# Expert part of a transformer kernel: another order of selection rounds, other places for f2 and y1, an earlier mask load

### What is the reference?

```python
x = _layernorm(x + attn(x, ...))            # y1 below
grouped = x.reshape(16, 128, 16, 1024)
logits = einsum('...btd,des->...btes', grouped, controller) + tie
perm = (logits == max(logits, axis=-3, keepdims=True))
sel = einsum('...btd,...btes->...besd', grouped, perm)
inner = relu(einsum('...besd,desf->...besf', sel, f1) + bias)
inter = einsum('...besf,esfd->...besd', inner, f2)
out = einsum('...besd,...btes->...btd', inter, perm)
x = _layernorm(x + out)
```

### What was edited?

The rounds go through (block, half) in another order, so that the first half of the tokens is done with after round 5. Rows 4 to 15 of YR then receive twelve of the 32 f2 slices, and the y1 rows are read back from DRAM into a new buffer YL while the pairs run. SE has its expert slot as the outer index. f2 is loaded in pieces during rounds 5 to 7. The mask and permutation rows 0 are loaded in the rounds, the BD buffers are cleared and built in rounds 6 and 7, and pair 0's second products stand between the first products of round 7.

```diff
+RND = ((0, 0), (0, 1), (1, 1), (1, 0), (2, 0), (3, 0), (2, 1), (3, 1))
...
-    SE1 = sbt("SE1", [128, NKC, 16, 128], BF16)
+    SE1 = sbt("SE1", [128, 16, NKC, 128], BF16)
...
-    IB = [sbt("IB%d" % i, [128, D], BF16)[:, :] for i in range(12)]
+    YL = sbt("YL", [128, 12, D], BF16)
...
-    SE = [sbt("SE0", [128, NKC, 16, 128], BF16), SE1]
+    SE = [sbt("SE0", [128, 16, NKC, 128], BF16), SE1]
...
-    F2 = [F20] + [sbt("F2%d" % i, [128, 8, D], BF16) for i in (1, 2)]
+    F23 = sbt("F23", [128, 8, D], BF16)
+    IB = [sbt("IB%d" % i, [128, D], BF16)[:, :] for i in range(8)]
...
-    F2v = [F2[i][:, :, :] for i in range(3)] + [F1c0.rearrange("p (j d) -> p j d", d=D)]
+    F2J = ([F20[:, j, :] for j in range(8)] + [YR[:, 8 + j, :] for j in range(8)]
+           + [YR[:, 4 + j, :] for j in range(4)] + [F1c0[:, (4 + j) * D:(5 + j) * D] for j in range(4)]
+           + [F23[:, j, :] for j in range(8)])
...
+    IB += [F1c0[:, i * D:(i + 1) * D] for i in range(4)]
...
+    def yrow(tt):
+        return YL[:, tt - 4, :] if 4 <= tt < 16 else YR[:, tt, :]
...
-            blk = it // 2
+            blk = RND[it][0]
...
-            tt = (it % 2) * 16 + a
+            tt = RND[it][1] * 16 + a
...
-        for pr in range(8):
-            f1pair(7, pr)
...
+                e.wait_ge(S["d_f2%d" % (b // 2)], (16, 64, 32, 48)[b // 2])
+            if k == 5:
+                e.wait_ge(S["d_f23"], 48)
+            if k >= 8:
                 ibdone(e, (k - 3) // 8, (k - 3) % 8)
-            elif k == 2:
-                e.wait_ge(S["v_bia"], 16)
+                if k == 8:
+                    e.wait_ge(S["v_bia"], 16)
+            elif k >= 2:
+                ibdone(e, 0, k - 2)
...
+            if b < 4:
+                f1pair(7, 2 * b)
+                f1pair(7, 2 * b + 1)
...
+            if half == 0 and tt in (4, 8, 12):
+                e.wait_ge(S["d_xsl%d" % (tt // 4 % 2)], 16 * (NS // 2 + (2 if tt == 12 else 1)))
             e.tensor_tensor(outbuf(tt)[:, half * 512:(half + 1) * 512], PK[6 + half][:, :],
-                            YR[:, tt, half * 512:(half + 1) * 512], ALU.add).then_inc(S["v_oz"], 1)
+                            yrow(tt)[:, half * 512:(half + 1) * 512], ALU.add).then_inc(S["v_oz"], 1)
...
-        e.wait_ge(S["p_f1"], 64)
-        e.wait_ge(S["s_sel"], SELA)
         for b in range(8):
             ibev(0, b)
+            if b == 0:
+                bias(7, 0)
+            if b == 2:
+                bias(7, 1)
...
+        def bdhalf(p, par):
+            if par:
+                e.wait_ge(S["g_bh"], p + 1)
+            elif p > 0:
+                e.wait_ge(S["g_bd"], p)
+            e.tensor_copy(BD[p % 2][hs(par), :, par * 16:(par + 1) * 16],
+                          IN[hs(par), :, p * 16:(p + 1) * 16]).then_inc(S["g_bd" if par else "g_bh"], 1)
...
+                if it == 6 and a == 1:
+                    e.wait_ge(S["d_pm"], 16 * NT)
+                    e.wait_ge(S["v_pt"], NT)
+                    e.memset(BD[0], 0).then_inc(S["g_ms"], 1)
+                if it == 6 and a == 9:
+                    e.memset(BD[1], 0).then_inc(S["g_ms"], 1)
+                if it == 7 and a == 8:
+                    e.wait_ge(S["g_ms"], 2)
+                    e.wait_ge(S["v_inn"], 12)
+                if it == 7 and a in (8, 10, 12, 14):
+                    e.wait_ge(S["g_P"], it * 16 + a + 1)
+                    bdhalf((a - 8) // 4, (a - 8) // 2 % 2)
+                    e.wait_ge(S["g_bd" if a in (10, 14) else "g_bh"], (a - 8) // 4 + 1)
...
-        e.wait_ge(S["d_pm"], 16 * NT)
-        for i in range(2):
-            e.memset(BD[i], 0).then_inc(S["g_ms"], 1)
-        e.wait_ge(S["g_ms"], 2)
-        e.wait_ge(S["v_inn"], 14)
-        bdbuild(0)
-        e.wait_ge(S["g_bd"], 1)
-        bdbuild(1)
...
-        e.wait_ge(S["d_pm"], 16 * NT)
-        e.wait_ge(S["p_f1"], 4)
-        f2load(0)
-        e.wait_ge(S["p_f1"], 16)
-        f1load(2)
-        e.wait_ge(S["p_f1"], 32)
-        f1load(3)
-        e.wait_ge(S["p_f1"], 48)
-        f2load(3)
-        e.wait_ge(S["p_f1"], 56)
-        f2load(1)
-        f2load(2)
...
+        e.wait_ge(S["p_f1"], 4)
+        f2load(F20[:, :, :], 0, 0, 8, 0)
+        e.wait_ge(S["p_f1"], 16)
+        f1load(2)
+        e.wait_ge(S["d_pm"], 16 * NT)
+        e.wait_ge(S["v_pt"], NT)
+        e.wait_ge(S["p_f1"], 24)
         pxload(0)
-        e.wait_ge(S["g_P"], 100)
-        e.dma_start(out=MG, in_=dC["maskg"]).then_inc(S["d_rx"], 16)
+        e.wait_ge(S["p_f1"], 32)
+        f1load(3)
+        for i in range(6):
+            e.wait_ge(S["p_f1"], 40 + 2 * i)
+            if i == 0:
+                e.wait_ge(S["g_P"], 96)
+                e.dma_start(out=MG, in_=dC["maskg"]).then_inc(S["d_rx"], 16)
+                e.wait_ge(S["p_sel"], 96)
+            if i < 4:
+                f2load(YR[:, 8 + 2 * i:10 + 2 * i, :], 1, 2 * i, 2 * i + 2, 1)
+            else:
+                f2load(YR[:, 2 * i - 4:2 * i - 2, :], 2, 2 * i - 8, 2 * i - 6, 2)
+        e.wait_ge(S["p_f1"], 52)
+        f2load(F23[:, 0:4, :], 3, 0, 4, 3)
+        e.wait_ge(S["p_f1"], 54)
+        f2load(F23[:, 4:8, :], 3, 4, 8, 3)
+        e.wait_ge(S["p_f1"], 56)
+        f2load(F1c0[:, 4 * D:8 * D].rearrange("p (j d) -> p j d", d=D), 2, 4, 8, 3)
         e.wait_ge(S["p_f1"], 64)
         pxload(1)
-        pxload(2)
+
+        def ylload(q):
+            e.dma_start(out=YL[:, 4 * q - 4:4 * q, :],
+                        in_=y1d[q * TW:(q + 1) * TW, :].rearrange("(a p) d -> p a d", p=128)
+                        ).then_inc(S["d_xsl%d" % (q % 2)], 16)
+
         for tt in range(NS):
             if tt % 2 == 1 and tt // 2 + 3 < NPR:
                 e.wait_ge(S["p_sct"], 4 * (tt // 2 + 1))
                 pxload(tt // 2 + 3)
+            if tt == 0:
+                pxload(2)
+            if tt in (1, 3, 5):
+                ylload(tt // 2 + 1)
```

More of the change, by code:

```diff
@@ L605, in vib, with ibbank @@
         return b + 1 if p == 0 else 4 * p + 4 + b // 2 + 1
+    def ibbank(k):
+        return 2 * (k % 2) if k < 8 else 2 * (k % 3)
     def ibdone(e, p, b):
@@ L637, in f1pair @@
                                  F1[blk % 2][:, kc, (2 * pr + par) * 64:(2 * pr + par + 1) * 64],
-                                 SE[it % 2][:, kc, 2 * pr + par, :],
+                                 SE[it % 2][:, 2 * pr + par, kc, :],
                                  start=(kc == 0), stop=(kc == NKC - 1))
@@ L678, in f2blk @@
             if p == 0 and b % 2 == 0:
-                e.wait_ge(S["d_f2%d" % (b // 2)], 16)
-            if k >= 3:
+                e.wait_ge(S["d_f2%d" % (b // 2)], (16, 64, 32, 48)[b // 2])
+            if k == 5:
+                e.wait_ge(S["d_f23"], 48)
+            if k >= 8:
                 ibdone(e, (k - 3) // 8, (k - 3) % 8)
-            elif k == 2:
-                e.wait_ge(S["v_bia"], 16)
+                if k == 8:
+                    e.wait_ge(S["v_bia"], 16)
+            elif k >= 2:
+                ibdone(e, 0, k - 2)
             elif k == 0:
@@ L688, in f2blk @@
                 for q in range(4):
-                    i = e.matmul(PK[2 * (k % 3) + half][q * 32:(q + 1) * 32, :], BD[p % 2][:, 4 * b + q, :],
-                                 F2v[b // 2][:, (4 * b + q) % 8, half * 512:(half + 1) * 512],
+                    i = e.matmul(PK[ibbank(k) + half][q * 32:(q + 1) * 32, :], BD[p % 2][:, 4 * b + q, :],
+                                 F2J[4 * b + q][:, half * 512:(half + 1) * 512],
                                  start=True, stop=True)
@@ L1028, in bias @@
         def bias(it, hb):
-            r0, g0 = (it // 2) * 8 + 4 * hb, (it % 2) * 128
+            r0, g0 = RND[it][0] * 8 + 4 * hb, RND[it][1] * 128
             e.wait_ge(S["p_f1"], it * 8 + 4 * hb + 4)
@@ L1049, in vector_C @@
                         e.wait_ge(S["p_f1"], (it - 1) * 8)
-                    e.tensor_copy(SE[it % 2][:, 0:4, :, a * 8:(a + 1) * 8],
+                    e.tensor_copy(SE[it % 2][:, :, 0:4, a * 8:(a + 1) * 8].rearrange("p e k g -> p k e g"),
                                   PK[(0, 2, 6)[n % 3]][:, :].rearrange("p (k e g) -> p k e g", e=16, g=8)
@@ L1063, in vector_C @@
         bias(6, 1)
-        bias(7, 0)
-        bias(7, 1)
         def ibev(p, b):
@@ L1069, in ibev @@
             e.wait_ge(S["p_f2"], k + 1)
+            if k == 0:
+                e.wait_ge(S["p_f1"], 56)
             if k >= IBR:
                 e.wait_ge(S["p_sct"], 4 * ((k - IBR) // 8 + 1))
-            e.tensor_copy(IB[k % IBR][:, 512:1024], PK[2 * (k % 3) + 1][:, :]).then_inc(S["v_ib"], 1)
+            e.tensor_copy(IB[k % IBR][:, 512:1024], PK[ibbank(k) + 1][:, :]).then_inc(S["v_ib"], 1)
         def outz(p, q):
@@ L1291, in scalar_C @@
                 for hb in ((1, 0) if a % 4 == 3 else (1,)):
-                    e.copy(SE[it % 2][:, 4 * hb:4 * hb + 4, :, a * 8:(a + 1) * 8],
+                    e.copy(SE[it % 2][:, :, 4 * hb:4 * hb + 4, a * 8:(a + 1) * 8].rearrange("p e k g -> p k e g"),
```

(35 more changed lines are left out.)

### Where does the old version spend its time?

How to read it: one execution, slowest core, us unless ns; L and a number is a source line. 1 busy time by engine, 2 the same in 40 slices (tenths; PEclk the granted TensorE clock), 3 DMA queues, 4 the chain that set the end, 5 groups by cost and what they waited for, 6 DMA issues and landing times.

```text
span 2165.3 us, 43667 instructions; the slowest of 8 cores (2134.4 to 2165.3 us)
## 1 busy us (share of the span) xinstructions
PE 1982.1 (92%) x14624; PEld 963.3 (44%) x14624; DVE 1131.6 (52%) x2023; ACT 836.1 (39%) x1518; POOL 551.2 (25%) x743
## 2 busy tenths in 40 slices
PE   1899999999999949899999999999999998948897
PEld 0344444444444424444444444444444446832232
DVE  1567787777778755332333333332424226735666
ACT  1676666666666521202011120202020105735665
POOL 3233433433433441200001000000000013424554
PEclk9999999999999979999999999999999999978999
DMA  8911221221221269991706244010100044255654
GB/s 91 147 25 41 45 55 41 47 53 41 50 51 31 59 96 148 157 132 31 98 30 75 63 52 86 12 49 12 35 26 27 15 142 162 81 138 88 118 115 131
DMA packets 109174, 156.79 MB, mean 72 GB/s; under 512 B 19312, under 2 KB 60912, under 8 KB 107936
## 3 DMA queue, kind: packets, MB, share of 16 engines
q0 software_dynamic: 53424, 68.33, 23.4%
q1 hardware_dynamic: 55536, 85.68, 14.7%
HBM read 172.49 MB, written 59.24 MB: 107 GB/s over the span
## 4 chain that ended last, share of the span: by engine, by line
PE 72%; DMA 10%; issue 5%; DVE 5%; ACT 3%; POOL 2%; SPq 2%; DVEq 0%; ACTq 0%; POOLq 0%
PE PK L520 13%; PE PK L526 13%; PE PK L294 12%; PE PK L593 11%; PE PK L302 5%; PE PK L312 4%; PE PK L652 3%; DMA XSL<-xsd 3%; PE PK L707 2%; DMA W<-w 2%; DMA fbias<-fb 1%; PE PK L636 1%; DMA F<-pmd 1%; SPq L1633 1%; DVE BF L789 1%
## 5 line engine op out<-in xcount | busy, mean ns | idle before, releaser
L1263 ACT ACTIVATE SL<-PK 128x512 bf16<-128x512 f32 (+1 forms) x176 | 105.0, 597 | 781.0 <-PE PK L520 752.0
L946 DVE TENSOR_TENSOR UB<-SL,PK 128x512 bf16<-128x512 bf16 x168 | 115.5, 688 | 404.3 <-PE PK L526 403.5
L520 PE MATMUL PK<-H,W 128*128 128x512 bf16 x1344 | 319.4, 381 | 6.5 <-DMA xsd<-permreg 6.0
L526 PE MATMUL PK<-H,W 128*128 128x512 bf16 x1344 | 318.2, 380 | 0.0
L593 PE MATMUL PK<-W,UB 128*128 128x512 bf16 x1408 | 306.5, 379 | 5.9 <-DVE ZB L1006 3.9
L593 PEld LDWEIGHTS PK<-W,UB 128*128 128x128 bf16 x1408 | 137.2, 98 | 170.7 <-issue 6.9
L526 PEld LDWEIGHTS PK<-H,W 128*128 128x128 bf16 x1344 | 131.7, 98 | 159.5 <-issue 1.6
L520 PEld LDWEIGHTS PK<-H,W 128*128 128x128 bf16 x1344 | 128.1, 98 | 154.4 <-issue 11.7
L1404 POOL TENSOR_TENSOR QT<-QR,EQ 128x512 bf16<-128x512 bf16 x64 | 74.5, 1164 | 421.7 <-ACT EQ L1186 421.7
L294 PE MATMUL PK<-HT,WQ 128*128 128x512 bf16 x512 | 121.2, 379 | 2.3 <-ACT KR L1156 2.2
L302 PE MATMUL PK<-WV,HT 128*128 128x512 bf16 x512 | 123.2, 384 | 0.0
(11 more groups left out here) (157 smaller groups left out, 3114.0 us busy)
## 6 DMA issues: line engine op xcount, KB each, us to landing
W<-w POOLq DMA_DIRECT2D x10, 1024.0 KB, 56.7
y<-OU SPq DMA_DIRECT2D x18, 512.0 KB, 9.9
x2d<-permreg SPq DMA_DIRECT2D x32, 256.0 KB, 2.0
xsd<-permreg SPq DMA_DIRECT2D x32, 256.0 KB, 2.0
X2L<-x2d SPq DMA_DIRECT2D x32, 256.0 KB, 3.4
XSL<-xsd SPq DMA_DIRECT2D x32, 256.0 KB, 3.1
f1d<-f POOLq DMA_DIRECT2D x4, 2048.0 KB, 24.7
f2d<-f POOLq DMA_DIRECT2D x4, 2048.0 KB, 44.3
```

The source lines that it names most:

```text
L520: i = e.matmul(PK[b1][0:rows, :], W1[:, kc, mc * 128:mc * 128 + rows], H2[t % 2][:, kc, :], start=(kc == 0), stop=(kc == NKC - 1))
L526: i = e.matmul(PK[b2][0:rows, :], W2[:, kc, mc * 128:mc * 128 + rows], H2[t % 2][:, kc, :], start=(kc == 0), stop=(kc == NKC - 1))
L946: e.tensor_tensor(UB[:, mc, :], SL[k % 2][:, :], PK[b2][:, :], ALU.mult).then_inc(S["v_u"], 1)
L1263: e.activation(SL[k % 2][0:rows, :], PK[w12bank(t, mc)[0]][0:rows, :], AF.Silu).then_inc(S["s_silu"], 1)
```

### What were the times without the change?

| | |
|---|---|
| time, median of 3 runs | 2183.37 us (2155.18 to 2188.3) |
| profiled execution | 2166.86 us |
| its span, slowest core (7) | 2165.3 us |
| spans of the 8 cores | 2134.4 to 2165.3 us |
| PE busy | 1982.1 us (92%) |
| DVE, ACT, POOL busy | 52%, 39%, 25% |
| expert part | from about 1800 us to the end |
| scatter L707 on the chain that ended last, from 1780 us on | 11.5% |

### What happened to the run time?

The edit saved 0.60% of the run time.

The changed kernel took 2146.87 us in the median of 19 runs. The kernel before took 2165.01 us over its 19 runs (2160.14 us over 27 runs beside four of the experiments, 2157.02 us over 13 beside the other two). The ratio is 0.9940, 95% interval 0.9921 to 0.9958: about 13 us faster. Some executions of either kernel run slower, with one or both dies at a lower granted clock, and every ratio here is taken from the others. The 2183.37 us from which the prediction started was the median of three runs from 2155.18 to 2188.3 us, so gains are compared by the ratio and not by differences from it.

The account below looks back on a forecast made before the run. The prediction took the expert part to be bound by pair 0's scatter waiting for a late mask load. Its terms, -27 - 2 + 8 + 1 = -20 us from 2183.37 us, gave 2163 us, range 2135 to 2182.

Parts of the forecast that it names:

- -27 for the gap: Before pair 0's scatter in the expert part: scatter starts from about 1922 instead of 1949.3 us, removing 27 us.
- -2 for the clock: TensorE in the gap before the scatter: the lower clock (0.69, then 0.89) goes with the gap, some 2 us saved.
- +8 for the y1 reads: First pairs: three 1 MB reads of 5.7 us each, two ahead of outputs that free a buffer, add 8 us.
- +1 for GpSimd: Last selection rounds: GpSimd's memsets and BD copies may hold up selection by 1 us.
- a mask that lands late: Before pair 0's scatter: mask load, reached late behind f2 and first permutation rows, lands at 1944.9; scatter starts at 1949.3 us.
- the last first product at 1911.5 us: Start of the gap before the scatter: only pair 0's second products remain, 11.48 us of work in 37 us.
- The last 3 MB of f2: Before the changed kernel's scatter: issued about 1901 to 1908, they take 16.5 us and release the scatter, from about 1922 us.
- The slow first pairs: Start of the pairs: 332 matmuls in 52 us against 380 in 47, about 11 us lost, not removed by the change.
- The strongest way to no gain: Rounds and pairs: f1 block 3 and last f2 delayed until 1935, y1 reads cost full 17 us, permutation loads late; 2190 us.

### Why was the prediction right about the direction and too high by a half?

Main cause. The scatter brings the expert outputs back to their tokens and needs permutation rows that GpSimd has multiplied by a mask. In the kernel before, the eight loads of pair 0's rows (64 KB each) and the mask load stood in the sync queue behind f2. TensorE of core 7 had pair 0's second products, those with f2, done at 1933.6 us and then stood for 15.69 us until the masked rows came:

```profile
1922.28 0.64 PE L636 MATMUL PK<-SE,F 128*64 128x128 bf16 x8 [5.77 <-issue]
...
1930.33 3.30 PE L689 MATMUL PK<-F,permreg 128*32 128x512 bf16 x32 [3.88 <-DMA F<-f2d]
1949.33 1.01 PE L707 MATMUL PK<-IB,permreg 128*128 128x512 bf16 x2 [15.69 <-POOL permreg L1521]
```

The last load of these rows and the mask stand in the DMA issues of core 7 from 1922 to 1945 us (size, us to landing):

```profile
permreg<-pmd SPq DMA_DIRECT2D x1, 64.0 KB, 25.4
permtm<-c_maskg SPq DMA_DIRECT2D x1, 64.0 KB, 22.4
```

That row load was issued at 1918.30, as the chain that ended last shows (start, length, what):

```profile
1918.30 4.05 SPq L1633
```

So the last row load landed at 1943.7 us and the mask at 1944.9. The mask was only the last of nine loads: on the eight cores the rows landed 0.3 to 3.6 us ahead of it, and moving the mask alone could have gained no more than that (an estimate from these landings; no run does it). The change issues mask and rows ahead of most of f2. Doing only that in the kernel before brought the first scatter from 145.4 to 132.1 us after the first selection matmul, with which the expert rounds begin, and the time to 0.9962 of before (0.9939 to 0.9984); undoing only that in the changed kernel put the first scatter back to 132.2 us and the time to 0.9999 (0.9963 to 1.0035). The change's own ratio is 0.9940 (0.9921 to 0.9958).

The other 10.6 us at the first scatter are shown only in part. With mask and rows early in the kernel before, TensorE still waited 3.8 to 7.4 us for f2 on the eight cores (median 5.2), and in the changed kernel, which loads f2 in pieces through the rounds, on no core. Putting pair 0 back behind all first products cost 2.0 us. No run changes the pieces of f2 alone. What these parts buy is in good part spent again, because f2 takes the place of y1 rows that must be read back: the kernel before with mask and rows early ended at 334.8 us and the changed kernel at 336.3 us in the profiled executions, though by the ratio some 5 us are left, with overlapping intervals. Without the reads, with the y1 term of twelve tiles left out, the changed kernel was at 0.9906 (0.9872 to 0.9940).

The prediction said 20 us of gain, as -27 for the gap, -2 for the clock, +8 for the y1 reads and +1 for GpSimd. Measured are 13 us by the ratio and 11.6 in the profiled executions, and these are -23.9 us at the first scatter, +8.1 from there to store 8 and +4.2 from store 8 to the end. The predicted time of 2163 us lies 16 us above the measured one because its starting point did: 2183.37 us from three runs, 2165.01 us from nineteen.

- The prediction lets the scatter wait for a mask that lands late: right, and shown by moving the mask and pair 0's rows in both kernels. That the rows landed almost as late as the mask, 1.2 us before it on core 7, is not in it.
- It reads the gap as starting behind the last first product at 1911.5 us, with pair 0's second products as all the work left. This reading is wrong: eight first products of the last round stood in the gap, 4.2 us of its 11.48 us of work, and so did 5.77 us without a semaphore and 3.88 us of waiting for f2 on core 7. The start of the scatter, from which the 27 us are counted, does not hang on it.
- -27 us for the scatter's start: 3 us too many. By the medians of the cores it is 23.9 us. The forecast was made on core 7, the slowest of the profiled execution. There the start did come 28.1 us sooner, counted from each execution's first selection (148.4 to 120.3), but the other cores' gaps before were shorter, with starts down to 141.2 us.
- The last 3 MB of f2 would release it: wrong. On no core of the changed kernel did TensorE wait for f2 there. On core 2 the last piece, issued at 1916.7, landed at 1922.4 us, 2 us ahead of the product that needs it, and the evictions to IB paced the last blocks (0.97 and 0.36 us).
- -2 us for the clock: not banked. The granted clock is 1.00 in the woven stretch instead of 0.69. But in the 52 us behind the first scatter its median over the cores is 0.90, where the kernel before had 0.95, because a wait of some 10 us for a PSUM bank now stands there: ahead of the 11.81 us wait of core 2 eight scatter matmuls took 1.90 us and right behind it 3.57. The low clock moved with the idle time.
- +8 us for the three y1 reads: 6.3 us up to store 8 and 7 us at the end with the reads taken out. The size is right partly by luck, as a read took 14.8 us to land instead of the 5.7 us reckoned with, and the pairs hid most of that.
- +1 us for GpSimd's memsets and copies: not seen. Selection took 108.9 us from first to last start against 110.5.
- The slow first pairs would stay, and do: 68.3 us from the first scatter to store 8 without the reads, 66.5 before.
- No term of the sum stood for the last twelve pairs, and they are the largest miss: from store 8 to the end the changed kernel took 140.2 us and the one before 136.0. No run shows that the change costs this. Sixteen of the 64 cores in the eight profiled executions, of the kernel before and of five variants, took 134.0 or 134.1 us there, and the cores of the kernel before alone span 134.1 to 146.6. What lengthens a core are gaps without a semaphore (7.71 us on core 7 of the kernel before) and waits for permutation rows (5.0 us together on its core 6), and one execution of each kernel does not tell whether they come more often after the change.

The strongest way to no gain, f2 pieces late until 1935 us and the reads at their full 17 us, did not come: the reads cost 7 us and f2 was in time.

### What carries over to other kernels?

Small loads that a whole stage needs must not be issued behind megabytes. Look in the chain of waits for a DMA of a few KB with a long landing, and then at the loads just ahead of it: here the mask stood last in the chain, but the rows issued before it landed 1.2 us earlier, and moving all nine loads gave about two thirds of the gain. When buffers are reused to load earlier, price what must be read back, and price it in the stretch where it will run, between stores that free too few buffers. Size a gap over all cores, not on the slowest one, which is in part the slowest because its gap was long.

### What did the runs show of the hardware?

The same 64 KB mask took 22.4 us to land behind f2 and permutation rows and 2.5 us ahead of them. In the kernel before, core 7's DMA engines ran at 313 to 399 GB/s until about 1927 us and under 90 GB/s after that, while the mask, issued at 1922.45, landed only at 1944.9 us. TensorE's wait for f2 ended at 1930.33, so f2 had landed by then. The last 14.6 us of the mask's 22.4 passed behind permutation rows, in small packets (of the 1723 packets from 1922 to 1945 us 1605 have under 2 KB), and only the time before that behind f2. The Trainium skill, page "DMA: Bandwidth & Descriptors", section "Queues, rings and completion order", says that an engine takes descriptors in ring order and that the semaphore's increment lands only after every earlier write of that engine; the landings agree with it, the last row load at 1943.7 us and the mask, issued right behind it, at 1944.9.

In the kernel before, TensorE stood still for 5.77 us on core 7 (4.40 on core 1, 3.02 on core 3) in the midst of the last first products, with no semaphore to wait for, while the DMA engines were 97% busy with f2; in the changed kernel the longest such gap at the end of core 2's rounds was 1.56 us. A gap of 4.80 us with the same label stands in the changed kernel's selection on core 2 at 1865 us, with the DMA engines 26% busy around it with packets of under 2 KB, so the change did not do away with them and bulk loads are not their only company. The traces also hold the packets of the instruction queues. From 1790 us on, the eight cores of the eight profiled executions have 86 such gaps of more than 1.5 us, and every one of them ended 0.9 to 2.3 us (median 1.44) after a packet of 16 KB on such a queue had been moved, while a core moves such a packet only every 12 us or so (32 in the 385 us from 1780 us on). Ahead of the gap's end on core 7 that packet took 2.67 us, on cores 1 and 3 it took 0.92 us. The Trainium skill, page "Runtime: NRT & Kernel Launch", section "Instruction fetch mechanics", says that instructions are fetched by DMA in 16 KiB blocks and that this is mostly hidden. The traces fit that as the cause of these gaps, with fetches that are not hidden here; why some come late no run isolates.
